# Slot attention in a decoder block: the softmax loop's orders on VectorE and ScalarE changed, and chunk 3's weights normalised where they are read

## The edit

The GpSimd, SyncE and TensorE lists stay as they are. On VectorE and ScalarE three things change:

- ScalarE no longer normalises chunk 3 (line 772 goes). Its factor `inv` is applied where `E3` is read: in the high part of the tail (ScalarE, scale), in the low part (VectorE, scalar_tensor_tensor) and in the sum (tensor_scalar for tile 0, scalar_tensor_tensor for the others).
- VectorE's low parts of a tile are spread between the scalings of a later tile, and the scaling of (m, c) waits for low part (m - 4, c) alone.
- On ScalarE the exponentials of tile 12 come ahead of the normalisation of tile 11.

```diff
                     act.activation(E3[0:n, m], E3[0:n, m], ACT.Exp, bias=inv[0:n, m, 0:1],
                                    accum_out=mx[0:n, m % AHEAD, NC + 1:NC + 2]).then_inc(exp_ok, 1)
+                def normalised(m):
+                    n = MROWS[m]
                     act.wait_ge(inv_ok, it * MT + m + 1)
                     act.activation(e[0:n, m % AHEAD], e[0:n, m % AHEAD], ACT.Copy, scale=inv[0:n, m, 2:3]).then_inc(p32_ok, 1)
-                    act.activation(E3[0:n, m], E3[0:n, m], ACT.Copy, scale=inv[0:n, m, 2:3]).then_inc(p32_ok, 1)
...
+                for m in range(MT - 2):
+                    exponentials(m)
+                    normalised(m)
+                    tile_hi(m)
+                for m in range(MT - 2, MT):
+                    exponentials(m)
+                for m in range(MT - 2, MT):
+                    normalised(m)
+                    tile_hi(m)
...
-                    elif c == 0:
-                        v.wait_ge(acc_ok, (it * MT + m - AHEAD) * 2 + 1)
-                        v.wait_ge(p_lo_ok, it * NP + (m - AHEAD + 1) * KEEP)
+                    elif c < KEEP:
+                        if c == 0:
+                            v.wait_ge(acc_ok, (it * MT + m - AHEAD) * 2 + 1)
+                        v.wait_ge(p_lo_ok, it * NP + (m - AHEAD) * KEEP + c + 1)
...
+                    else:
+                        v.scalar_tensor_tensor(out=p_lo[0:n, slot], in0=E3[0:n, m], scalar=inv[0:n, m, 2:3], in1=p_hi[0:n, slot].bitcast(F32),
+                                               op0=ALU.mult, op1=ALU.subtract).then_inc(p_lo_ok, 1)
...
+                    elif m == 0:
+                        v.tensor_scalar(part3, E3[0:n, m], inv[0:n, m, 2:3], None, ALU.mult).then_inc(acc_ok, 1)
+                    else:
+                        v.scalar_tensor_tensor(out=part3, in0=E3[0:n, m], scalar=inv[0:n, m, 2:3], in1=part3,
+                                               op0=ALU.mult, op1=ALU.add).then_inc(acc_ok, 1)
...
+                for m in range(AHEAD + 1, MT):
                     for c in range(NC):
+                        if c < KEEP:
+                            lo(m - 3, c)
                         scale_scores(place_of[(m, c)])
-                        if m > AHEAD + 1 and c == 1:
+                        if c == 1:
                             inverse(m - 2)
                     negated(m)
-                    tile_lo(m - 3 if m < AHEAD + 2 else m - 2)
+                    sum_weights(m - 3, 0)
+                    sum_weights(m - 3, 1)
```

More of the change, by code:

```diff
@@ L747, in weights_hi @@
                     n = MROWS[m]
-                    src = e[0:n, m % AHEAD, chunk(c)] if c < KEEP else E3[0:n, m]
-                    act.activation(p_hi[0:n, slot], src, ACT.Copy).then_inc(p_hi_ok, 1)
+                    if c < KEEP:
+                        act.activation(p_hi[0:n, slot], e[0:n, m % AHEAD, chunk(c)], ACT.Copy).then_inc(p_hi_ok, 1)
+                    else:
+                        act.activation(p_hi[0:n, slot], E3[0:n, m], ACT.Copy, scale=inv[0:n, m, 2:3]).then_inc(p_hi_ok, 1)
                 def updates_hi(c):
@@ L762, in _, with exponentials @@
                 act.activation(rsb[:, chunk(LAST)], bank[6], ACT.Copy).then_inc(rsb_last, 1)
-                for m in range(MT):
+                def exponentials(m):
                     n = MROWS[m]
@@ L847, in weights_lo @@
                     n = MROWS[m]
[L848 removed]
                     v.wait_ge(p_hi_ok, it * NP + j + 1)
[L850 removed]
+                    if c < KEEP:
+                        v.tensor_tensor(p_lo[0:n, slot], e[0:n, m % AHEAD, chunk(c)], p_hi[0:n, slot].bitcast(F32), ALU.subtract).then_inc(p_lo_ok, 1)
+                    else:
+                        v.scalar_tensor_tensor(out=p_lo[0:n, slot], in0=E3[0:n, m], scalar=inv[0:n, m, 2:3], in1=p_hi[0:n, slot].bitcast(F32),
+                                               op0=ALU.mult, op1=ALU.subtract).then_inc(p_lo_ok, 1)
                 def inverse(m):
@@ L885, in _, with lo @@
                 slots_lo(v, it, LAST, DH - 1)
[L886 to L891, removed]
+                def lo(m, c):
+                    weights_lo(m * KEEP + c, m, c, (m % 2) * KEEP + c)
                 for i, (m, c) in enumerate(lead):
@@ L900, in _ @@
                         inverse(0)
-                tile_lo(0)
-                for m in range(AHEAD, MT):
+                    if (m, c) == (3, 2):
+                        lo(0, 0)
+                sum_weights(0, 0)
+                inverse(1)
+                lo(0, 1)
+                lo(0, 2)
+                scale_scores(place_of[(AHEAD, 0)])
+                sum_weights(0, 1)
+                scale_scores(place_of[(AHEAD, 1)])
+                scale_scores(place_of[(AHEAD, 2)])
+                lo(1, 0)
+                scale_scores(place_of[(AHEAD, 3)])
+                negated(AHEAD)
+                inverse(2)
+                sum_weights(1, 0)
+                lo(1, 1)
+                lo(1, 2)
+                sum_weights(1, 1)
+                for m in range(AHEAD + 1, MT):
                     for c in range(NC):
+                        if c < KEEP:
+                            lo(m - 3, c)
                         scale_scores(place_of[(m, c)])
-                        if m == AHEAD and c == 0:
-                            inverse(1)
-                        if m > AHEAD + 1 and c == 1:
+                        if c == 1:
                             inverse(m - 2)
                     negated(m)
-                    tile_lo(m - 3 if m < AHEAD + 2 else m - 2)
[L911 to L917, removed]
+                    sum_weights(m - 3, 0)
+                    sum_weights(m - 3, 1)
+                for c in range(KEEP):
+                    lo(MT - 3, c)
+                inverse(MT - 2)
+                sum_weights(MT - 3, 0)
+                sum_weights(MT - 3, 1)
+                inverse(MT - 1)
+                for c in range(KEEP):
+                    lo(MT - 2, c)
+                sum_weights(MT - 2, 0)
+                for c in range(KEEP):
+                    lo(MT - 1, c)
+                sum_weights(MT - 2, 1)
+                sum_weights(MT - 1, 0)
+                sum_weights(MT - 1, 1)
                 for m in range(MT):
```

29 lines of the change are left out of this document (18 added, 11 removed).

## The program it belongs to

```
k_proj, v_proj = rmsnorm(P) @ Wk.T, rmsnorm(P) @ Wv.T          # P: 1601 x 256
for _ in range(3):
    q = rmsnorm(slots) @ Wq.T                                  # slots: 2048 x 256
    scores = q @ k_proj.T * scale
    attn = softmax(scores, axis=-2)                            # over the slots
    attn = attn / (sum(attn, axis=-1) + eps)                   # over the context rows
    slots = gru_cell(attn @ v_proj, slots)
```

## The kernel as it stood

| | us |
|---|---|
| median of 3 runs | 1453.31 |
| lowest, highest | 1444.6, 1454.62 |
| the profiled execution | 1452.9 |
| its span | 1451.2 |

### Profiler output for the unedited kernel

How to read it: one execution, slowest core, us unless ns; L and a number is a source line. 1 busy time by engine, 2 the same in 40 slices (tenths; PEclk the granted TensorE clock), 3 DMA queues, 4 the chain that set the end, 5 groups by cost and what they waited for, 6 DMA issues and landing times. The chain is left out here.

```text
span 1451.2 us, 19688 instructions
## 1 busy us (share of the span) xinstructions
PE 1259.7 (87%) x6374; PEld 1043.4 (72%) x6374; DVE 917.4 (63%) x2022; ACT 688.9 (47%) x1219; POOL 291.7 (20%) x366
## 2 busy tenths in 40 slices
PE   3898799659899999989999989999963999999960
PEld 3456688437687788767787868778753999999960
DVE  4325766456786466777546777745466777777747
ACT  4112323154567333656643366653341777777734
POOL 5703200020000000000000000000004566666633
PEclk9999899778999999999899989989955999999985
DMA  5000000500000100000000000006091111111134
GB/s 194 1 0 1 0 19 26 173 20 1 1 0 1 30 8 16 1 1 1 0 30 16 8 1 0 1 15 247 1 342 51 38 43 43 43 43 43 43 121 133
DMA packets 44904, 63.73 MB, mean 44 GB/s; under 512 B 7136, under 2 KB 35745, under 8 KB 44449
## 3 DMA queue, kind: packets, MB, share of 16 engines
q1 hardware_dynamic: 38148, 48.00, 10.1%
q0 software_dynamic: 4416, 12.06, 2.7%
q10 hardware_dynamic: 2272, 2.81, 0.5%
HBM read 50.47 MB, written 12.39 MB: 43 GB/s over the span
## 5 line engine op out<-in xcount | busy, mean ns | idle before, releaser
L76 PE MATMUL x_psum<-x_s_lo,x_kq_hi 128*128 128x512 f32 (+1 forms) x312 | 131.9, 423 | 23.1 <-DVE x_mx L838 21.3
L707 POOL TENSOR_TENSOR x_sq<-x_sq 128x512 f32<-128x512 f32 x12 | 15.5, 1289 | 617.2 <-ACT x_sq L693 617.2
L76 PE MATMUL x_psum<-x_p_lo,x_v_hi 128*128 128x512 f32 (+1 forms) x312 | 130.3, 418 | 3.6 <-DVE x_p_lo L850 3.6
L78 PE MATMUL x_psum<-x_p_hi,x_v_hi 128*128 128x512 f32 (+1 forms) x312 | 128.9, 413 | 0.0
L77 PE MATMUL x_psum<-x_p_hi,x_v_lo 128*128 128x512 f32 (+1 forms) x312 | 128.9, 413 | 0.0
L77 PE MATMUL x_psum<-x_s_hi,x_kq_lo 128*128 128x512 f32 (+1 forms) x312 | 127.9, 410 | 0.0
L78 PE MATMUL x_psum<-x_s_hi,x_kq_hi 128*128 128x512 f32 (+1 forms) x312 | 127.3, 408 | 0.0
L838 DVE CUSTOM_DVE_ANT_0 x_e<-x_psum,x_rsb,x_rs 128x512 f32<-128x512 f32 (+1 forms) x117 | 86.3, 748 | 46.7 <-PE x_psum L78 45.8
L76 PE MATMUL e_bank<-e_w_lo,e_g_hi 128*128 128x256 f32 x368 | 107.6, 292 | 0.1
L76 PE MATMUL e_bank<-e_xT_lo,e_w_hi 128*128 128x256 f32 x368 | 105.4, 287 | 1.4 <-DVE e_xT_lo L1729 1.4
L77 PE MATMUL e_bank<-e_xT_hi,e_w_lo 128*128 128x256 f32 x368 | 105.2, 286 | 0.0
(11 more groups left out here) (356 smaller groups left out, 3370.1 us busy)
## 6 DMA issues: line engine op xcount, KB each, us to landing
w<-in_w SPq DMA_DIRECT2D x16, 1024.0 KB, 12.7
w<-scratch_results SPq DMA_DIRECT2D x8, 512.0 KB, 8.2
x_rsb<-scratch_thin_inv SPq DMA_DIRECT2D x12, 256.0 KB, 3.8
x_rsb<-scratch_thin_rs SPq DMA_DIRECT2D x9, 256.0 KB, 3.8
a_x<-in_x SPq DMA_DIRECT2D x1, 2048.0 KB, 12.1
sT<-in_xT ACTq DMA_DIRECT2D x1, 2048.0 KB, 12.3
scratch_x<-a_h SPq DMA_DIRECT2D x4, 512.0 KB, 2.9
r_x<-scratch_x SPq DMA_DIRECT2D x4, 512.0 KB, 6.5
```

The costliest lines, as they stand in the source:

```text
L76: pe.matmul(out, w_hi, x_lo, start=start, stop=False)
L78: return pe.matmul(out, w_hi, x_hi, start=False, stop=stop)
L707: pool.tensor_tensor(sq[:, 0], sq[:, 0], sq[:, 1], ALU.add).then_inc(sum_ok, 1)
```

## Measured

Change in run time: -2.9%.

| | before | after |
|---|---|---|
| median, us | 1450.07 (4 runs, 1444.6 to 1454.62) | 1407.80 (4 runs, 1405.85 to 1408.73) |
| the profiled execution | 1452.9 | 1407.5 |
| its span | 1451.2 | 1405.7 |
| cross-attention, first score to last gate product (starts) | 722.26 | 674.62 |

The ratio of the medians is 0.971, with an interval of 0.967 to 0.975: 2.9% faster. Forecast were 1405.5 us and a range of 1400 to 1424; the median is 2.3 us above the forecast, the profiled execution 2.0. That length has a chance term too: the half clock at its head lasts 3.3 to 5.3 us from one profile to the next, worth up to 1.0 us.

What follows compares the result with a forecast made beforehand. TensorE, busy for 87% of the span, bounds the kernel, so only its waits can pay. 9.7 + 6.15 = 15.85 us an iteration, 47.5 in three, from 1452.9: 1405.5 us; 1400 to 1411 (chance 0.70), up to 1424 with the clock falling.

Steps and rivals of the forecast that it cites:

- First place: End of the lead, before TensorE resumes behind score (4,0): wait shrinks by 0.9 us, about 1.25 us of idle stays.
- What would show it: Signs listed beforehand; if right, three scaling-line waits of 1.2 to 1.3 us, none on the low-part line, 226.5 us an iteration.
- Second place: Section 6 (tile 6's scores, tile 2's updates): 4.92 us stall goes; 9.7 us gained an iteration from lead's end, clock included.
- Third place: The drain, ahead of tile 12's updates: no wait, 8.37 us instead of 14.51 to the row sum; 6.1 us gained an iteration.
- The other parts: ScalarE's dropped chunk-3 normalisations worth only 0.5 us used in the lead; VectorE's scalar_tensor_tensor 0.69 each, 2.3 us an iteration beside TensorE.
- The sum: 9.7 + 6.15 = 15.85 us an iteration, 47.5 in three, taken from the profiled 1452.9.
- Later stages keep their work: Stages behind cross-attention: work unchanged, no term in the forecast.
- Rival 1: Clock still falls at the drain and lead's end, 4.75 and 1.5 us: 1420 for the drain alone, 1424 both; chance 0.18.
- Rival 2: Second stall partly returns as VectorE's list from (4,1) to (5,0) is nearly full: 3.7 us an iteration, 1417; chance 0.07.
- Rivals 3 and 4: Slower, late p_hi stopping TensorE in sections 5 to 12, about 1494, chance 0.02; no effect or effects cancelling, 0.03.

Runs made afterwards that it cites:

- Experiment 1: Changed kernel with VectorE's lead and sections 4 and 5 in the old order, drain and unscaled chunk 3 kept: median 1435.33 us, ratio to before 0.986.
- Experiment 2: Changed kernel with the drain in the old order on VectorE and ScalarE, lead in the new one: median 1416.87 us, ratio to before 0.976.
- experiment 3: Changed kernel with chunk 3 normalised by ScalarE as before, new orders kept: cross-attention 675.10 us; runs of 1377.08, 1407.29, 1408.58 and 1375.55.
- experiment 6: Changed kernel with 15 small VectorE memsets ahead of tile 11's low parts in the drain: one run, 1406.66 us, cross-attention 675.45.
- experiment 12: The changed kernel itself run a third time: runs of 1409.38, 1393.66, 1406.22 and 1406.34 us, median 1406.28, cross-attention 674.69.
- experiment 4: Kernel before, its orders kept, with chunk 3 unscaled alone: runs of 1405.38, 1445.14, 1417.5 and 1445.05 us, cross-attention 707.63.
- Experiment 7: Changed kernel with score (4,0) right behind tile 0's first sum, ahead of inverse(1) and low parts (0,1), (0,2): median 1407.36 us, cross-attention 674.87.
- experiment 11: Changed kernel with (4,0) behind tile 0's first sum, (5,0) behind tile 1's, the rest spread: median 1396.81 us, cross-attention 672.05.
- experiment 5: Changed kernel with 11 small VectorE memsets ahead of tile 12's low parts in the drain: one run, 1412.15 us, cross-attention 679.00.
- experiment 8: The changed kernel run again, nothing changed: median 1407.88 us, the profiled run 1392.37, cross-attention 673.77.
- experiment 9: Changed kernel with 17 small VectorE memsets ahead of tile 12's low parts in the drain: one run, 1411.48 us, cross-attention 681.58.
- experiment 10: Changed kernel with 23 small VectorE memsets ahead of tile 11's low parts in the drain: one run, 1411.04 us, cross-attention 678.95.

## Review

### Why the prediction was right, point by point

- **First place.** Forecast: the wait goes from 2.34 to 1.42, counted from where the matmul was due. Measured 357.55 - 356.16 = 1.39. VectorE's steps came as listed: inverse(1) 0.27, two low parts 1.19, the score. The profile has 1.22 to 1.24 of idle three times, as said under "What would show it".
- **Second place.** Forecast: no wait in section 6, and 23.73 us from the due matmul to tile 2's first update. Measured 379.95 - 356.16 = 23.79. ScalarE had exp(1) done at 354.73 and began to normalise tile 1 at 355.67 (355.5 forecast, 358.55 before), and that is where the chain of the 4.92 us had begun. Experiment 1 puts this wait and the first place's back by the old order alone.
- **Third place.** Forecast: 8.37 us from the first 65-row update to the row sum. Measured 463.64 - 455.26 = 8.38, with no idle and no half clock. Experiment 2 puts the wait back by the old order.
- **The other parts.** The chunk-3 sum was forecast at 0.74 to 0.75 alone and 0.69 in a row:

```profile
L897 DVE SCALAR_TENSOR_TENSOR x_acc<-x_E,x_inv,x_acc x36: 734/744/748, 364.7 to 910.7; 128x512 f32<-128x512 f32 x33, 65x512 f32<-65x512 f32 x3
```

```profile
458.48 2.06 DVE L870 SCALAR_TENSOR_TENSOR x_p_lo<-x_E,x_inv,x_p_hi 128x512 fp32r<-128x512 f32 x3
```

Three tail low parts take 2.06, 0.69 each. By this and line 1887's rows, the rule of the Trainium skill ("Vector Engine (DVE) Microarchitecture Reference", "Points that are easy to get wrong") that two SBUF sources that are not bf16 halve scalar_tensor_tensor does not hold here: f32 on 512 columns would then be over 1.2 us. The unscaled chunk was worth 1.4 us in all (experiment 3), in the drain and not in the lead, where the forecast had used it.

- **The sum.** 47.5 us forecast, 47.6 measured in cross-attention. The last stage came out 1.9 us longer (1005.2 to 1405.7, 400.5 us, against 1052.6 to 1451.2, 398.6), with the same instructions; that is nearly the whole distance to the forecast. In the first 97 us of it the granted clock reads lower, before and then after:

```profile
1052.60:1150.00 97.40, 61.12 (x382) 0.66 0.47 155
```

```profile
1005.20:1102.60 97.40, 62.30 (x362) 0.61 0.47 154
```

It does not account for it: experiments 6 and 12 both have 0.62 there, and from the start of the last gate product to the end of the span they take 403.4 and 406.5 us. Over the fourteen profiles this part takes 403.2 to 406.7 us, in the changed kernel itself 405.2, 405.8 and 406.5, and before it was 403.4. So the 1.9 us lie within its spread; the forecast had "Later stages keep their work" and no term for that spread.
- **Chance in the total.** The forecast took its stalls and its starting time from one execution, 2.8 us above the median of before, in which the clock had fallen in all nine places. By the medians the gain is 42.3 us, between the profiled executions 45.4.

- **Rival 1** (the clock still falls) had its condition right and not its effect: 1.24 us of idle stayed in the lead, and the clock did not fall there in any of the 27 such waits that the profiles of the changed kernel and its variants show. The forecast rested here on one other wait of that length (rows 4); why the clock stays up is not known. The clock was dangerous for the comparison in another way: half of the forecast gain was clock (4.75, 1.5 and some 2 us an iteration), taken from one profiled execution. In experiments 1, 2 and 4 the same short waits (those of up to 2.3 us) bring it down in some iterations and not in others. The sum closed because the execution that gave the starting time had a fall in all nine places, and the one after had none behind a wait. Neither was sure beforehand: that part is luck.
- **Rival 2** (VectorE's list up to (5,0) is nearly full): no wait came in the change itself, but the margin was as thin as said. Experiment 7 used it up and found 0.68 us of idle ahead of (5,2); experiment 11 made room and had it back.
- **Rivals 3 and 4** did not show: no wait at the head of a section anywhere, and 2.9% gained.
- **Where my expectations failed** were sizes that no row had given: the drain's wait with the old order (0.6 expected, 1.6 measured; in experiment 4, 0.6 and 0.92), the memset step, and the length of idle as the thing that decides the clock. Experiment 7 was expected to win 1 to 3.5 us and won nothing.

### What to carry to other kernels

A stall is found by asking what its engine's list holds between the last thing the waiter had and the one it waits for; here two tiles' worth of low parts and sums stood in one lump, and spreading them between the scalings cost nothing and freed 4.9 us three times over. Before moving an item ahead, count what still stands ahead of the next deadline, and who waits for what you put behind it: experiment 7 took the score ahead of an inverse that ScalarE waits for and won nothing, experiment 11 cleared the next deadline too and won 2.6 us. Take what the clock gives back from several executions, since a fall behind a short wait comes in one iteration and not in the next.

### What the runs showed of the hardware

**The granted clock behind short waits.** In cross-attention TensorE is busy up to each wait and behind it. Idle of 1.22 to 1.45 us with full-row matmuls behind: no fall in 30 (three in the lead in each of nine profiles, the changed kernel's and those of experiments 2, 3, 5, 6, 8, 9, 10 and 12, and three in the drain in experiment 10). Idle of 1.97 to 2.25: before 3 of 3, experiment 1 2 of 3, experiment 4 1 of 3. Idle of 4.92 to 5.05, in the same three profiles: 9 of 9. Ahead of 65-row updates: 0.92 us 1 of 3, 1.22 (before) 3 of 3, 1.41 0 of 3, 1.59 1 of 3. Once down it stayed for up to 10.1 us though TensorE was busy all the time. Neither the length of the idle nor the rows behind it decide alone; what does stays open.

**The first stage has two paces.** Line 490 in the loop of the decay attention (ns min/median/max), first in the changed kernel, then with the orders alone (experiment 3):

```profile
L490 PE MATMUL a_bank<-a_hn,a_kcat x32: 612/625/634, 43.0 to 114.6; 128*19 128x256 f32 x32
```

```profile
L490 PE MATMUL a_bank<-a_hn,a_kcat x32: 379/392/634, 42.8 to 85.1; 128*19 128x256 f32 x32
```

The last of the 32 matmuls starts at 114.6 or at 85.1 us, 29.5 us apart, on code that no kernel here touches. In experiment 8's profile the median is 615 with a minimum of 379, the last at 99.1, and the run is about 15 us shorter than the others. The expectations of experiments 8 and 12 put this down to the clock. It is not the granted clock as recorded, which reads 1.00 from 43.8 to 85.5 us with either pace:

```profile
43.80:85.50 41.70, 41.70 (x114) 1.00 0.00 1
```

```profile
43.80:85.50 41.70, 41.70 (x194) 1.00 0.00 1
```

What it is stays open. The profiles of experiments 3, 4 and 8 show it; the other short runs, without a profile, are put down to it by their length. They came with every kind of kernel: the one before (1413.71 and 1425.12), the changed one (1392.37, profiled, and 1393.66) and variants. Whoever compared medians of four alone would have called the orders without the unscaled chunk 16 us better than the whole change (1392.19 against 1407.80), when they are 1.4 us worse.
